# GRU candidate bias written into PSUM by ScalarE each step, a two-element scan, and update multipliers in the MoE transpose bank

**Profile.** The page is one execution under the profiler, slowest core; times in us unless marked ns, Lnnn a source line. Parts: engine busy times, 40 slices in busy tenths (PEclk is TensorE's granted clock), DMA queues, the critical chain, the costliest instruction groups (busy, mean ns, idle before and its releaser), DMA issues.

```text
span 491.5 us, 33340 instructions
## 1 busy us (share of the span) xinstructions
PE 473.2 (96%) x14670; PEld 367.6 (75%) x14670; DVE 384.2 (78%) x1709; ACT 207.6 (42%) x1004; POOL 99.8 (20%) x521
## 2 busy tenths in 40 slices
PE   7899999999999999999999999999999999999897
PEld 6566767777777777777777877777677777877676
DVE  2666668777888789887888779888898778887775
ACT  2233334444444434444444444454444444444341
POOL 1221222222222222222222222222222222222100
PEclk9999999999999999999999999999999999999999
DMA  4122220000000000000000000000000000000000
GB/s 150 57 69 71 77 80 4 5 5 15 17 4 6 15 26 4 5 4 16 26 5 5 4 26 15 5 4 15 26 4 7 4 16 15 5 4 16 15 0 23
DMA packets 8259, 10.68 MB, mean 22 GB/s; under 512 B 1329, under 2 KB 6705, under 8 KB 8114
## 3 DMA queue, kind: packets, MB, share of 16 engines
q1 hardware_dynamic: 8114, 8.55, 5.6%
HBM read 7.50 MB, written 1.05 MB: 17 GB/s over the span
## 4 chain that ended last, share of the span: by engine, by line
PE 85%; DVE 12%; issue 2%; ACT 0%; POOL 0%; POOLq 0%; DVEq 0%
PE ps_r L745 19%; PE ps_z L745 11%; PE ps_hn L740 10%; PE ps_gu L815 8%; PE ps_moe L838 7%; PE ps_gu L811 7%; PE ps_r L723 6%; PE ps_gu L895 5%; PE ps_gi L769 3%; DVE ps_hn L523 2%; DVE ps_hn L508 2%; DVE ps_r L505 2%; DVE ps_r L518 2%; PE ps_z L723 2%; DVE hid L534 2%
## 5 line engine op out<-in xcount | busy, mean ns | idle before, releaser
L415 ACT ACTIVATE cand_mul<-ps_r 128x8 f32<-128x8 f32 x256 | 47.1, 184 | 194.9 <-DVE ps_r L505 194.0
L376 POOL TENSOR_TENSOR hist<-hid,ones 128x8 f32<-128x8 f32 x256 | 53.0, 207 | 362.7 <-DVE hid L534 362.7
L505 DVE STREAM_TRANSPOSE ps_r<-ps_r 128x64 f32<-128x64 f32 x256 | 67.5, 264 | 72.8 <-PE ps_r L745 70.9
L745 PE MATMUL ps_r<-w_hh,hid 128*8 128x64 f32 x4096 | 106.4, 221 | 10.3 <-DVE hid L534 9.6
L745 PE MATMUL ps_z<-w_hh,hid 128*32 128x64 f32 x4096 | 110.4, 224 | 0.7 <-issue 0.6
L740 PE MATMUL ps_hn<-w_hh,hid 128*4 128x64 f32 x4096 | 104.5, 219 | 0.9 <-issue 0.5
L745 PEld LDWEIGHTS ps_r<-w_hh,hid 128*8 128x8 f32 x4096 | 61.0, 94 | 49.8 <-DVE hid L534 36.1
L745 PEld LDWEIGHTS ps_z<-w_hh,hid 128*32 128x32 f32 x4096 | 88.4, 142 | 0.9 <-issue 0.8
L740 PEld LDWEIGHTS ps_hn<-w_hh,hid 128*4 128x4 f32 x4096 | 69.0, 87 | 2.2 <-issue 0.7
L508 DVE STREAM_TRANSPOSE ps_hn<-ps_hn 128x64 f32<-128x64 f32 x256 | 67.9, 265 | 1.5 <-PE ps_hn L740 1.1
L523 DVE STREAM_TRANSPOSE ps_hn<-ps_z 128x64 f32<-128x64 f32 x256 | 67.9, 265 | 1.1 <-ACT ps_z L418 1.1
(11 more groups left out here) (117 smaller groups left out, 433.7 us busy)
## 6 DMA issues: line engine op xcount, KB each, us to landing
gate_up<-in_gu SPq DMA_DIRECT2D x8, 256.0 KB, 2.7
x_pre<-in_x_c SPq DMA_DIRECT2D x8, 128.0 KB, 2.0
down<-in_dn SPq DMA_DIRECT2D x8, 128.0 KB, 2.3
x_res<-in_x_c SPq DMA_DIRECT2D x8, 128.0 KB, 2.1
out_c<-out_sb SPq DMA_DIRECT2D x8, 128.0 KB, 1.9
w_hh<-in_w_hh SPq DMA_DIRECT2D x1, 768.0 KB, 5.6
w_ih<-in_w_ih SPq DMA_DIRECT2D x1, 512.0 KB, 4.1
w_ih<-in_w_ih SPq DMA_DIRECT2D x1, 256.0 KB, 4.1
```

Of the source, the lines that this page charges most:

```text
L505: nc.vector.transpose(turned_r[:, :], ps_r[:, 0:BLOCK]).then_inc(r_turned, 1)
L745: last = nc.tensor.matmul(gate_round(ps, quad, steps), hid_in_round(s, k, steps), gate_cols(w_hh, k, gate, quad), start=False, stop=True, ...
```

**Timings so far.**

- time, median of 3 (lowest, highest): 493.69 us (493.35, 494.1)
- profiled execution: its time, its span: 493.27 us, 491.5 us
- busy: PE, DVE, ACT, POOL: 96%, 78%, 42%, 20%
- granted TensorE clock: 1.00 in every stretch
- chain that ended last: PE 85%, DVE 12%, issue 2%
- GRU steps in the stretch from 120 to 360 us: 136, so 1.765 us each

**Task.**

```python
def cell(h, x):
    gi = x @ W_ih + b_ih
    gh = h @ W_hh + b_hh
    i_r, i_z, i_n = jnp.split(gi, 3, axis=-1)
    h_r, h_z, h_n = jnp.split(gh, 3, axis=-1)
    r = jax.nn.sigmoid(i_r + h_r)
    z = jax.nn.sigmoid(i_z + h_z)
    n = jnp.tanh(i_n + r * h_n)
    h_new = (1.0 - z) * n + z * h

# first mixture, per expert e (the shared one has no probs)
xin = probs.T[:, :, None] * x[None]
gate, up = jnp.split(einsum('etd,edf->etf', xin, gate_up_w), 2, axis=-1)
out = einsum('eti,eid->etd', silu(gate) * up, down_w)
```

**Modification.**

- The bias of hn is laid out once as rows of the quadrant layout. ScalarE copies it into the output of hn in PSUM ahead of each step, and the hn products add to it (they used to start from zero). The PE waits for that copy in each step.
- The candidate scan has two elements a value instead of three (16 instead of 24 along each partition); its multiplier loses the slot that held 1.
- The update multipliers move from the bank of hn to ps_t. The MoE transposes of the GRU chunks go from ps_t to free columns of ps_gu, and the router logits to ps_moe0.
- In the GRU chunks both halves of a unit's gate/up product are now issued at s = 3u + 1, after the previous unit's transpose has been copied out.
- The placing of the inputs waits for the previous candidate scan, and no more for h.

```diff
--- before.py
+++ after.py
@@ -42,7 +42,6 @@
 ROUND = QF // B
 ROUNDS = STEPS // ROUND
 PAIR = 2
-UPD_AT = BLOCK + ROUND * 3 * HB + 2
 
 
 def build(nc, x_c, small_d, bias_d, w_ih_d, w_hh_d, r0_d, gu_d, dn_d, sg_d, su_d, sd_d, r1_d, d1_d, u1_d, out_c):
@@ -83,7 +82,9 @@
 
 
         hid = [sb(f"hid{i}", [P, (2 * ROUND - 1) * HID + 2]) for i in range(2)]
-        cand_mul = sb("cand_mul", [P, 3 * HB])
+        cand_mul = sb("cand_mul", [P, 2 * HB])
+        hn_bias = sb("hn_bias", [P, BLOCK])
+        hn_bias_rows = sb("hn_bias_rows", [P, BLOCK])
         gi_n = sb("gi_n", [P, HALVES, P])
         gi_rz = sb("gi_rz", [P, 2 * D])
         hist = [sb(f"hist{i}", [P, HALVES, P]) for i in range(2)]
@@ -123,12 +124,12 @@
         ps_z = bank("ps_z", [P, 512])
         turned_r = ps_r[:, BLOCK:2 * BLOCK]
         z_rows = ps_z[:, BLOCK:2 * BLOCK]
-        cand_out = ps_r[:, 3 * BLOCK:3 * BLOCK + 3 * HB]
-        cand_in = ps_hn[:, BLOCK:BLOCK + (ROUND - 1) * 3 * HB + 3 * BLOCK]
-        upd_mul = ps_hn[:, UPD_AT:UPD_AT + 3 * BLOCK]
+        cand_out = ps_r[:, 3 * BLOCK:3 * BLOCK + 2 * HB]
+        cand_in = ps_hn[:, BLOCK:BLOCK + (ROUND - 1) * 2 * HB + 2 * BLOCK]
         ps_gi = bank("ps_gi", [P, 512])
         ps_gu = bank("ps_gu", [P, 512])
         ps_t = bank("ps_t", [P, 512])
+        upd_mul = ps_t[:, 0:3 * BLOCK]
         ps_moe0 = bank("ps_moe0", [P, 512])
         ps_moe1 = bank("ps_moe1", [P, 512])
 
@@ -148,6 +149,9 @@
         h_ready = sem("h_ready")
         r_summed = sem("r_summed")
         hn_summed = sem("hn_summed")
+        hn_bias_turned = sem("hn_bias_turned")
+        hn_placed = sem("hn_placed")
+        hn_opened = sem("hn_opened")
         z_summed = sem("z_summed")
         r_turned = sem("r_turned")
         z_rows_ready = sem("z_rows_ready")
@@ -199,7 +203,7 @@
         WARM_UPS = 4
         SMALL_LOADS, MOE_LOADS = 2, 2 * E0 + 7
         LOAD_EVERY = 3
-        CLEARS, BIASES, POOL_CONSTS = 8, 3, 5
+        CLEARS, BIASES, POOL_CONSTS = 7, 3, 5
         GI_COPIES = 2
         CONV_OPS = HALVES * TAPS
         TAIL_BANKS = 4
@@ -256,7 +260,7 @@
 
         def round_slots(i):
 
-            steps = cand_in[:, 0:ROUND * 3 * HB].rearrange("p (m c n) -> p c m n", c=HALVES, n=3)
+            steps = cand_in[:, 0:ROUND * 2 * HB].rearrange("p (m c n) -> p c m n", c=HALVES, n=2)
             return steps[:, :, :, i]
 
         def runs_after(n, least):
@@ -293,7 +297,12 @@
             return s - 6 if moe0 and not gru else s
 
         def turned_bank(u, gru):
-            return ps_t if gru or u % 2 == 0 else ps_gi
+            if gru:
+                return ps_gu[:, 2 * I0:2 * I0 + P]
+            return (ps_t, ps_gi)[u % 2][:, 0:P]
+
+        def logits0_bank(gru):
+            return (ps_moe0 if gru else ps_t)[:, 0:E0]
 
         def rank0_at(gru):
 
@@ -397,9 +406,16 @@
                 n = STEPS * q + ROUND * rnd
                 if rnd == 0:
                     act.wait_ge(in_ready, HALVES * (q + 1))
-                act.wait_ge(h_ready, n + 1)
-                nc.scalar.activation(round_slots(2), gi_n[:, :, QF * rnd:QF * (rnd + 1)], ACT.Copy)\
+                if runs_after(n, 1):
+                    act.wait_ge(arg_ready, n)
+                nc.scalar.activation(round_slots(1), gi_n[:, :, QF * rnd:QF * (rnd + 1)], ACT.Copy)\
                   .then_inc(in_placed, 1)
+
+            def place_hn_bias(n):
+
+                if runs_after(n, 1):
+                    act.wait_ge(arg_ready, n)
+                nc.scalar.activation(ps_hn[:, 0:BLOCK], hn_bias_rows[:, :], ACT.Copy).then_inc(hn_placed, 1)
 
             act.wait_ge(biases_ready, BIASES)
 
@@ -407,18 +423,23 @@
             for gate in range(GI_COPIES):
                 copy_gi(0, gate)
             place_in(0)
+            act.wait_ge(hn_opened, 1)
             place_round(0, 0)
+            act.wait_ge(hn_bias_turned, 1)
+            place_hn_bias(0)
 
             def gru_step(c, s):
                 n = STEPS * c + s
                 act.wait_ge(r_turned, n + 1)
-                nc.scalar.activation(slot(cand_mul[:, :], 3, 2), of_step(halves_of(turned_r[:, :]), s), ACT.Sigmoid)\
+                nc.scalar.activation(slot(cand_mul[:, :], 2, 1), of_step(halves_of(turned_r[:, :]), s), ACT.Sigmoid)\
                   .then_inc(cand_parts, 1)
                 act.wait_ge(z_summed, n + 1)
                 nc.scalar.activation(z_rows[:, :], ps_z[:, 0:BLOCK], ACT.Sigmoid, scale=-1.0).then_inc(z_rows_ready, 1)
                 act.wait_ge(arg_ready, n + 1)
 
-                nc.scalar.activation(hid_slot(s, 1), slot(cand_out[:, :], 3, 2), ACT.Tanh).then_inc(upd_parts, 1)
+                nc.scalar.activation(hid_slot(s, 1), slot(cand_out[:, :], 2, 1), ACT.Tanh).then_inc(upd_parts, 1)
+                if n + 1 < T:
+                    place_hn_bias(n + 1)
 
             def run(c, gru, pre, moe0, moe1):
                 for s in range(STEPS if gru else TAIL_STEPS):
@@ -455,7 +476,7 @@
                             free = n if gru or u == 0 else n - 1
                             if runs_after(free, 1):
                                 act.wait_ge(down_summed, free)
-                            nc.scalar.activation(hidden0_c[u % 2][:, :], turned_bank(u, gru)[:, 0:P], ACT.Copy)\
+                            nc.scalar.activation(hidden0_c[u % 2][:, :], turned_bank(u, gru), ACT.Copy)\
                               .then_inc(hidden0_c_ready, 1)
                     if moe1:
                         q = c - 2
@@ -481,7 +502,7 @@
         @block.vector
         def _(dve):
 
-            for part in (ps_r[:, 0:BLOCK], ps_hn[:, 0:BLOCK], ps_z[:, 0:BLOCK], cand_mul[:, :],
+            for part in (ps_r[:, 0:BLOCK], ps_z[:, 0:BLOCK], cand_mul[:, :],
                          upd_mul[:, :], hid[0][:, :], hid[1][:, :], x1[:, :, 0:CARRY]):
                 nc.vector.memset(part, 0.0).then_inc(cleared, 1)
             dve.wait_ge(loaded_small, 16 * SMALL_LOADS)
@@ -491,21 +512,21 @@
                                     b_hr[:, :, None].to_broadcast([P, HALVES, P]), ALU.add)\
               .then_inc(biases_ready, 1)
             dve.wait_ge(cleared, CLEARS)
-            nc.vector.memset(slot(cand_mul[:, :], 3, 1), 1.0).then_inc(masks_ready, 1)
             nc.vector.memset(turned_slot(upd_mul[:, :], 3, 1), -1.0).then_inc(masks_ready, 1)
             nc.vector.tensor_copy(hid_cols(0), cond).then_inc(h_ready, 1)
-            nc.vector.tensor_copy(round_slots(0), b_hn[:, :, None].to_broadcast([P, HALVES, QF]))\
+            nc.vector.tensor_copy(halves_of(hn_bias[:, :]), b_hn[:, :, None].to_broadcast([P, HALVES, QF]))\
               .then_inc(biases_ready, 1)
             dve.wait_ge(biases_ready, BIASES)
-            dve.wait_ge(masks_ready, 2)
+            nc.vector.transpose(hn_bias_rows[:, :], hn_bias[:, :]).then_inc(hn_bias_turned, 1)
+            dve.wait_ge(masks_ready, 1)
             dve.wait_ge(pool_const, POOL_CONSTS)
 
             def turn_rh(c, n, s):
                 dve.wait_ge(r_summed, n + 1)
                 nc.vector.transpose(turned_r[:, :], ps_r[:, 0:BLOCK]).then_inc(r_turned, 1)
                 dve.wait_ge(hn_summed, n + 1)
-                at = 3 * HB * (s % ROUND)
-                nc.vector.transpose(turned_slot(cand_in[:, at:at + 3 * BLOCK], 3, 1),
+                at = 2 * HB * (s % ROUND)
+                nc.vector.transpose(turned_slot(cand_in[:, at:at + 2 * BLOCK], 2, 0),
                                     halves_of(ps_hn[:, 0:BLOCK])).then_inc(cand_parts, 1)
 
             def candidate(c, n, s):
@@ -514,8 +535,8 @@
                 if s % ROUND == 0:
                     dve.wait_ge(in_placed, n // ROUND + 1)
 
-                at = 3 * HB * (s % ROUND)
-                nc.vector.tensor_tensor_scan(cand_out[:, :], cand_mul[:, :], cand_in[:, at:at + 3 * HB],
+                at = 2 * HB * (s % ROUND)
+                nc.vector.tensor_tensor_scan(cand_out[:, :], cand_mul[:, :], cand_in[:, at:at + 2 * HB],
                                              0.0, ALU.mult, ALU.add).then_inc(arg_ready, 1)
 
             def turn_z(n):
@@ -575,7 +596,7 @@
             def moe0_part(q, s, gru):
                 if s == rank0_at(gru):
                     dve.wait_ge(logits0_summed, q + 1)
-                    nc.vector.tensor_copy(logits0[:, :], ps_t[:, 0:E0]).then_inc(logits0_ready, 1)
+                    nc.vector.tensor_copy(logits0[:, :], logits0_bank(gru)).then_inc(logits0_ready, 1)
                 if s == rank0_at(gru) + 1:
 
                     dve.wait_ge(logits0_ready, q + 1)
@@ -732,14 +753,16 @@
 
 
                 for ps, gate, summed in ((ps_r, 0, r_summed), (ps_hn, 2, hn_summed), (ps_z, 1, z_summed)):
-                    if gate == 2 and s % ROUND == 0:
-                        pe.wait_ge(in_placed, n // ROUND + 1)
+                    if gate == 2:
+                        pe.wait_ge(hn_placed, n + 1)
+                        if s % ROUND == 0:
+                            pe.wait_ge(in_placed, n // ROUND + 1)
```

(25 more changed lines are left out.)

**Effect.** The kernel now needs 3.9% more time.

The changed kernel takes 512.70 us (median of 4, 511.85 to 514.62) against 493.52 us; the ratio is 1.0391, with a 95% interval of 1.0363 to 1.0419. It is slower by 19 us. The profiled execution took 513.11 us with a span of 511.4 us.

A forecast was written before the change was run, and what follows sets the result against it. It took TensorE's work in the 63 GRU steps with both halves to bound them: 63 x 0.20 = 12.6 us added to the old kernel's 493.52 us, less about 1 us for small savings, gave 505 us, range 497 to 510.

The forecast's parts named there:

- The shorter scan buys almost nothing, as VectorE's turn of z waits for ScalarE's z sigmoid: Candidate scan in each GRU step: 16 elements instead of 24 save perhaps 10 to 20 ns of 0.21 us, off the path.
- The other side of the forecast: Candidate scan lies on the loop, its 15 ns return 256 times, paired products fit into slack: about 490 us; faster 0.10.
- The bias copy fits between Tanh and the next step, and the further wait may cost a few ns: ScalarE's copy of some 0.2 us fits before the next step; TensorE's further wait before hn may cost a few ns a step.
- The steps relieved of the first half gain nothing: GRU steps that lose a half of the gate/up product gain nothing, since they already wait for h.
- A step with a pair is 0.20 us over: TensorE in GRU steps with both halves: about 1.97 us against a mean step of 1.765; 63 x 0.20 = 12.6 us.
- About 1 us off for small savings: Whole kernel: about 1 us taken off the forecast time for small savings.

**Why the prediction had the direction and the cause right and the size wrong.**

The main cause: both halves of a gate/up product stand in one GRU step (a pair), and TensorE is then not free when the state h is ready. With nothing but that move in the old kernel it took 511.97 us, ratio 1.0378; with everything but that move it took 493.32 us, ratio 0.9990. The change as a whole took 512.70 us against 493.52 us, ratio 1.0391. The forecast was 505 us, 497 to 510. The step of it that failed is how much longer a GRU step with a pair lasts: put at 0.20 us and measured at 0.29 us on average.

- **"The shorter scan buys almost nothing, as VectorE's turn of z waits for ScalarE's z sigmoid": right.** The scan went from 212 to 196 ns in all 256 steps, and the turn of z still starts 0.03 to 0.04 us after the sigmoid's end. In chunk 0, which has no mixture work, all steps but two changed by no more than 0.03 us, and those two changed as well where only a warm-up product was added to the old kernel. The other side of the forecast, 15 ns in each step and about 490 us, did not come.
- **"The bias copy fits between Tanh and the next step, and the further wait may cost a few ns": right.** The copy takes 226 ns on a ScalarE that is busy 45% of the time; the kernel with the copy, the wait and the scan, but without the pair, was within 0.3% of the old one.
- **"The steps relieved of the first half gain nothing": right.** In one such step TensorE idles 0.39 us for h, and the step lasts 1.75 us as before. The 63 of them together changed by less than 0.1 us.
- **"A step with a pair is 0.20 us over": this term was too small.** It is 0.33 to 0.35 us in six of nine such steps and 0.20 to 0.23 us in three. Over the 63 steps (chunks 1 to 7) the excess in the trace is 18.5 us, 0.29 us each, against 12.6 us in the forecast. The 5.9 us missing here are most of the 7.7 us between 505 and 512.70. The other steps of these chunks came to 1.1 us less than before, so the chunks took 17.5 us more. The two halves took what was forecast, 0.53 to 0.54 us and 0.43 us. What was missed is the way back from wide products to the narrow ones of the gates. A wide instruction of 128 columns takes 0.11 us when another wide one follows, yet from the first of the two in the last wide product to the start of r's product it took 0.32 us (268.68 to 269.00), about 0.10 us more than twice 0.11. Where the inputs of a gate follow the pair directly, the second half takes 0.53 us instead of 0.43 (273.86 to 274.39). Before the change this way back was there too (0.31 us, 271.94 to 272.25 in its trace), but h became ready at 272.19, so it cost nothing. A smaller point, worth about 0.01 us a step: five of the nine steps have a wide product of 128 to 136 columns behind the pair, a sixth has the inputs of z and of r, and only three the inputs of r alone, while the forecast gave both kinds the same weight.
- **"About 1 us off for small savings": this had no row behind it,** and it is below what the times can tell: without the pair the ratio was 0.9990, interval 0.9968 to 1.0013. The traces show one such saving, 0.08 to 0.09 us in the last step of a chunk, which is there with and without the pair and not when the pair alone is moved. That is about 0.5 us in all.
- **The start was left out.** In the profiled execution the first update scan came 2.8 us later, as the 16 weight loads for the input products took 3.49 us instead of 1.86 us. The same start in the kernel without the pair ran at 1.86 us, and the old kernel with an added warm-up product took 493.38 us, ratio 0.9992. So the added product does not always bring the slow rate. How often the changed kernel has it is not shown: its three other executions took 511.85, 514.62 and 512.30 us and the profiled one 513.11 us, and with the fourth warm-up product opening the bank of hn and no fifth it took 510.70 us, with ranges that overlap. What share of the 19 us lies there is open; it was 2.8 us in the profiled execution.

The Trainium skill, "TensorEngine Tiling (Array Packing)", Key Properties, says that a change of the tiling mode drains TensorE. That agrees with the 0.10 us seen between the last wide product and the first narrow one. In that gap the weight loads of the narrow product have not begun either: the loads of the second half end at 274.06, and those of the inputs of r start with their product at 274.39 (weight loads of the changed kernel below). That the drain is the reason is argued from the rows and was not tested by itself.

```profile
273.65 0.41 PEld L840 LDWEIGHTS ps_gu<-gate_up,hist 128*128 128x128 f32 x2
274.39 0.12 PEld L744 LDWEIGHTS ps_r<-gi_rz,ident 128*8 128x8 f32 x8 [0.33 <-issue]
```

Not tried: a form of the change with the multipliers left in the bank of hn. ScalarE's bias copy and VectorE's turn of z would then use one bank at the same time. Leaving that bank is what pushed the transposes into ps_gu and thus the two halves into one step.

**What to carry to other kernels.**

A step of a recurrence has slack on the filling engine only up to its length: work moved from one step to another is paid in the step that overflows, less the slack it had (0.43 us moved in, up to 0.35 us paid), and the step it left returns nothing. Count each step with all that stands in it, and add the switch back to the recurrent products, which is hidden as long as h comes last and shows once it doesn't. Buffers moved to save 16 ns a step, off the path, cost over 18 us through the order of work that came with their new banks.

**What the runs showed of the hardware that was not expected.**

- A switch from products of 128 x 128 to those of the four-quadrant layout took about 0.10 us beyond the stream of the last one (0.20 to 0.21 us for an instruction that takes 0.11 us among its like). In the other direction, the filler began 0.36 us after z's first instruction, against 0.22 to 0.23 us from one gate product to the next.
- The candidate scan went from 212 to 196 ns when 8 of 24 elements left: 2 ns an element, and an estimate of about 164 ns (212 - 24 x 2) that does not depend on the length.
- At the start the same 16 weight loads ran in 1.86 us in five profiles and in 3.49 us in one, though TensorE had been at work since 2.15 us (2.16 us in the slow one) and the granted clock of the first 22 us is given as 1.00 in both cases. The ratio is near that of TensorE's two levels, 2.4 and 1.2 GHz. The Trainium skill, "TensorE: Matmul & The Clock Gate", What's actually happening, says that where the clock rises differs from run to run of one kernel. The two profiles with the same start do differ so, if the half rate is the lower clock, which the granted clock of the profile does not show. That section of the Trainium skill gives about 500 ns either way for it; here one of the two had the half rate until 11.67 us and the other the full rate by 6.88 us, which is over 4 us apart.
